# Attention in 64-row tiles, one maxima slot behind each block's scores, 16 probability slots, GpSimd normalises

## The chip, the core and the metric

The kernel runs on one core of a Trainium2 chip. The metric is the device time in microseconds, from launch to end, of one execution. Engines are named TensorE (PE), VectorE (DVE), ScalarE (ACT), GpSimd (POOL) and SyncE (SP, which only issues DMAs here). SBUF is the on-chip working memory, PSUM the memory that TensorE accumulates into.

## What is computed

The input is x of 512 channels by 4096 pixels, in float32. The attention part is the one that changes:

```
q, k, v = conv1x1(gn(x), wq), conv1x1(gn(x), wk), conv1x1(gn(x), wv)   # 8 heads of d = 64, 4096 tokens
AA   = sum(q * q, axis=-1)
sim  = -(AA[:, :, None] + AA[:, None, :] - 2 * (q @ k.T)) * d ** -0.5
attn = softmax(sim, axis=-1)
x    = x + conv1x1(attn @ v, wo)
x    = x + einsum('bchw,cd->bdhw', gn(x), tpl)                          # a 63-tap filter over the channels
```

In this program half of AA, with a minus sign, is added to q @ k.T, and ScalarE takes exp(0.25 * that). The term of AA that belongs to the query is a constant of a row and drops out of the softmax. What a row needs instead is its maximum, which is subtracted before the exponential.

## The kernel before

Three functions follow one another, each a block with its own barrier: `projections` (q, k, v and AA into scratch tensors in HBM), `attention`, and `output_and_convolution`.

**Tiles.** `attention` works through TILES = 32 tiles. A tile is a pair of heads and 512 queries. The 4096 keys of a pair are JT = 32 blocks of 128 keys, taken in STEPS = 8 steps of STEP = 4 blocks. Scores are laid out with keys on the partitions, so that a block of scores is 128 keys by 2 heads by 512 queries.

**Splitting.** q and k are held as a high and a low part in float32r, so that products are nearly exact. `score` issues two matmuls per head and block: L590 contracts 128 rows (the high and the low part of k against the high part of q, stacked), L592 contracts 67 rows (the high part of k against the low part of q, two rows for AA, one for the maximum). A block takes four matmuls of 512 columns. They write one of two slots of `scores` in PSUM. ScalarE turns a slot into a slot of `probs` (L667, PSLOTS = 8 slots).

**Adding up.** `times_v` (L600) multiplies a block of probabilities with v, in float32, both heads into different column halves of `out_ps`. The sums of the probabilities are made by adding slots: 24 of 32 blocks on GpSimd (L830), 8 on VectorE (L749). `sum_denominators` (L756) adds the two sums, `denominators` (L608) sums over partitions with a matmul with ones, `invert` (L765) takes the reciprocal in two halves out of PSUM, and `normalise` (L772) multiplies. All of these of tile t run during tile t + 1.

**Maxima.** While tile t is attended, the row maxima of tile t + 1 are found: 64 units (UNITS), each a matmul of 66 rows with queries on the partitions (L576) into one of two slots of `max_ps`, and a reduction on VectorE (L723) of 128x512 to 128x1. UNITS_OF_STEPS sets how many units a step takes (8 or 9, 4 in the last). In the stream of TensorE a unit stands behind each head's scores. At the end `turn_maxima` (L583) transposes the 128x8 maxima, `copy_maxima` (L738) takes them out of PSUM, and ScalarE's queue issues the two DMAs that put them into a row of `q_two` (L684, `load_r`). The maxima of tile 0 are found ahead of everything, with reductions of 128x1024 (L802).

**Order.** Each engine's order is written by hand, as loops per engine, with semaphores between them. In one step TensorE does the scores and units, then `times_v` for the four blocks of the step before. VectorE does the units, then one addition, then what the step has besides (denominators in step 0, reciprocals in 3 and 4, normalising in 5). A wait blocks all that stands behind it on its engine.

Of the kernel before, what the change touches and what calls it, by code (L numbers as in the profile page):

```python
# [28 lines left out]
F32 = mybir.dt.float32  # L29
# [25 lines left out]
UNITS_OF_STEPS = (8, 8, 8, 9, 9, 9, 9, 4)  # L55
PSLOTS = 8
POOL_SLOTS = (1, 2, 3, 5, 6, 7)
# [4 lines left out]
KM_DMAS, KAB_DMAS, QM_DMAS, QAB_DMAS = 4, 7, 2, 6  # L62
# [59 lines left out]
def projections(nc, x, wq_t, wk_t, wv_t, gmat_d, sel_d, q_s, k_s, v_s, aa_s):  # L122

    with ExitStack() as ctx:
# [18 lines left out]
        aa_st = sb("p1_aa_st", [HEADS, 2, 2, CH], F32R)  # L143
        gmat = sb("p1_gmat", [P, P])
# [30 lines left out]
        v_done = sem("p1_v_done")  # L175
        aa_hi_done = sem("p1_aa_hi_done")
# [22 lines left out]
        def _(sp):  # L199
# [9 lines left out]
            def store(k, slot):  # L209
                n = 2 * k + slot  # L210
                for m in range(CT):
                    for kind, dst in enumerate((q_s, k_s)):
                        sp.wait_ge(qk_lo_done, 8 * n + 2 * m + kind + 1)
                        for h in range(2):
                            sp.dma_start(dst[2 * m + h, :, :, bass.ts(n, CH)].rearrange("s c n -> c s n"),
                                         qk_st[h * D:(h + 1) * D, kind, :, :].bitcast(F32)
                                         ).then_inc(qk_stored[kind], 16)
                    sp.wait_ge(v_done, 4 * n + m + 1)
                    sp.dma_start(v_s[:, :, 4 * n + m, :].rearrange("q p d -> p q d"),
                                 v_st[:, m % 2, :].rearrange("p (q d) -> p q d", q=CT)  # L220
                                 ).then_inc(v_stored[m % 2], 16)
                sp.wait_ge(aa_lo_done, n + 1)
                sp.dma_start(aa_s[:, :, bass.ts(n, CH)], aa_st[:, slot, :, :].bitcast(F32)).then_inc(aa_stored[slot], 16)

# [3 lines left out]
            for s in range(2):  # L228
                sp.wait_ge(qk_stored[s], 32 * CT * NCH)
                sp.wait_ge(v_stored[s], 16 * CT * NCH // 2)  # L230
                sp.wait_ge(aa_stored[s], 16 * NCH // 2)

        @block.scalar
        def _(act):
# [14 lines left out]
            def evacuate(k, slot, prepare=True):  # L249
                n = 2 * k + slot  # L250
                for m in range(CT):
                    for kind in range(2):
                        p = 3 * m + kind
                        act.wait_ge(qk_ready, 8 * n + 2 * m + kind + 1)
                        wait(act, qk_stored[kind], 32 * (4 * n + m))
# [13 lines left out]
                wait(act, aa_stored[slot], 16 * k)  # L269
                nc.scalar.copy(aa_st[:, slot, 0, :], aa_ps[0:HEADS, :]).then_inc(aa_hi_done, 1)  # L270
# [135 lines left out]
def attention(nc, ident_d, q_s, k_s, v_s, aa_s, o_s):  # L406

    with ExitStack() as ctx:
# [3 lines left out]
        def sem(name):  # L412
# [47 lines left out]
        den_ready = sem("p2_den_ready")  # L460
        den_inverted = sem("p2_den_inverted")
# [12 lines left out]
        def units_of(step):  # L474
            return range(sum(UNITS_OF_STEPS[:step]), sum(UNITS_OF_STEPS[:step + 1]))

        @block.sync
        def _(sp):
            sp.dma_start(ident[:, :], ident_d).then_inc(consts_loaded, 16)

            def load_k_max(pair, c):
                for h in range(2):
                    cols = slice(c * CH, (c + 1) * CH)
                    sp.dma_start(k_max[0:D, h, cols].bitcast(F32),
                                 k_s[2 * pair + h, 0, :, cols]).then_inc(km_loaded[c], 16)
                    sp.dma_start(k_max[D:D + 2, h, cols].bitcast(F32),
                                 aa_s[2 * pair + h, :, cols]).then_inc(km_loaded[c], 16)

            def load_k_and_v(pair, c):
                cols = slice(c * CH, (c + 1) * CH)  # L490
                for h in range(2):
                    head = 2 * pair + h
                    sp.dma_start(k_one[:, h, cols].bitcast(F32),
                                 k_s[head, :, :, cols].rearrange("s c n -> (s c) n")).then_inc(kab_loaded[c], 16)
                    sp.dma_start(k_two[0:D, h, cols].bitcast(F32), k_s[head, 0, :, cols]).then_inc(kab_loaded[c], 16)
                    sp.dma_start(k_two[D:D + 2, h, cols].bitcast(F32),
                                 aa_s[head, :, cols]).then_inc(kab_loaded[c], 16)
# [3 lines left out]
            def load_q_max(pair, chunk, slot):  # L501
                for h in range(2):
                    sp.dma_start(q_max[0:D, slot, h, :].bitcast(F32),
                                 q_s[2 * pair + h, 0, :, bass.ts(chunk, CH)]).then_inc(qm_loaded[slot], 16)

            def load_q(pair, chunk, slot):
                for h in range(2):
                    head, cols = 2 * pair + h, bass.ts(chunk, CH)
                    sp.dma_start(q_one[0:D, slot, h, :].bitcast(F32),
                                 q_s[head, 0, :, cols]).then_inc(qab_loaded[slot], 16)  # L510
                    sp.dma_start(q_one[D:P, slot, h, :].bitcast(F32),
                                 q_s[head, 0, :, cols]).then_inc(qab_loaded[slot], 16)
                    sp.dma_start(q_two[0:D, slot, h, :].bitcast(F32),
                                 q_s[head, 1, :, cols]).then_inc(qab_loaded[slot], 16)

            load_q_max(0, 0, 0)
            for c in range(NCH):
                load_k_max(0, c)
            load_q(0, 0, 0)
            load_q_max(0, 1, 1)  # L520
            sp.wait_ge(k_two_set, 1)
# [3 lines left out]
            def queries_ahead(pair, t, slot, maxima=True):  # L525

                tile = NCH * pair + t


                sp.wait_ge(scores_ready, JT * tile + 1)  # L530
                if maxima:
                    load_q_max((tile + 2) // NCH, (tile + 2) % NCH, slot)
                load_q((tile + 1) // NCH, (tile + 1) % NCH, 1 - slot)

            def plain_tiles(pair):
                with sp.Fori(0, (NCH - 2) // 2, 1) as k:
                    for slot in range(2):
                        queries_ahead(pair, 2 * k + slot, slot)

            with sp.Fori(0, HEADS // 2 - 1, 1) as pair:  # L540
                plain_tiles(pair)


                tile = NCH * pair + NCH - 2
                queries_ahead(pair, NCH - 2, 0)
                for c in range(NCH):
                    sp.wait_ge(max_ready, UNITS * (tile + 1) + 8 * (c + 1))
                    load_k_max(pair + 1, c)

                tile = NCH * pair + NCH - 1  # L550
                queries_ahead(pair, NCH - 1, 1)
                for c in range(NCH):
                    sp.wait_ge(scores_ready, JT * tile + 4 * (c + 1))
                    sp.wait_ge(probs_used, JT * tile + 4 * (c + 1))
                    load_k_and_v(pair + 1, c)
            plain_tiles(HEADS // 2 - 1)
            queries_ahead(HEADS // 2 - 1, NCH - 2, 0, maxima=False)

        @block.tensor
        def _(pe):  # L560
            pe.wait_ge(consts_loaded, 16)
            pe.wait_ge(ones_set, 1)
            pe.wait_ge(q_max_set, 1)

            def maximum_unit(tile, slot, u, out, start=False):

                c, h, s = u // 8, (u % 8) // 4, u % 4
                if u == 0:
                    pe.wait_ge(qm_loaded[slot], 16 * QM_DMAS * (tile // 2 + 1))
                if u % 8 == 0:  # L570
                    pe.wait_ge(km_loaded[c], 16 * KM_DMAS * (tile // NCH + 1))
                if not start:
                    wait(pe, max_read, UNITS * (tile - 1) + u - 1)
                elif u >= 4 and u % 2 == 0:
# [632 lines left out]
```

## Time and profile before

| | us |
|---|---|
| median of 3 runs (3035.06 to 3041.2) | 3035.17 |
| the profiled execution, its own time | 3030.03 |
| its span, first to last instruction | 3028.2 |
| PE, DVE, POOL, ACT busy in the span | 2926.8, 2223.5, 2087.0, 1224.4 |
| the mean granted TensorE clock, as a share of 2.4 GHz | 0.981 |

The profile is a page about one execution and a set of views of its trace. A line of the timeline reads: start, duration, engine, line of the kernel, operation, output <- inputs, count, and in brackets how long the engine had been idle and what released it. Matmul durations overlap, since matmuls are pipelined. The distance from one start to the next is the rate.

### The profile page before, as it was taken

How to read it: one execution, taken by the hardware profiler on the slowest of the kernel's cores; microseconds unless marked ns; L12 is line 12 of the kernel's file. 1: busy time of each engine (PE TensorE's matmuls, PEld its weight loads, DVE VectorE, ACT ScalarE, POOL GpSimd, SP SyncE). 2: the span in 40 equal slices, each digit the busy share in tenths (PEclk: the TensorE clock that was granted, in tenths of full speed). 3: DMA queues.
4: the chain of work that ended last, by engine and by line, in shares of the span. 5: the costliest groups of instructions: out<-in, count | busy, mean ns of one | idle time of the engine just before them, and what ended most of it. 6: DMA issues, size and time to landing. Idle time of an engine off the chain costs nothing. (4 is left out here: it accounts for less than half of the span.)

```text
span 3028.2 us, 42885 instructions
## 1 busy us (share of the span) xinstructions
PE 2926.8 (97%) x12324; PEld 1769.6 (58%) x12324; DVE 2223.5 (73%) x2794; ACT 1224.4 (40%) x1338; POOL 2087.0 (69%) x793
## 2 busy tenths in 40 slices
PE   4999799999999999999999999999999999999797
PEld 3888455555555555555555555555555555555385
DVE  5332568887878788878788878788888888886367
ACT  2333134444444444444444444444444444444313
POOL 1111167888888888888888888888888888888603
PEclk9999689999999999999999999999999999999899
DMA  5555710000012200000123000001130000000152
GB/s 209 154 150 152 197 27 15 18 18 18 18 36 81 76 17 17 17 17 17 32 61 100 17 17 17 17 17 28 49 115 17 17 17 17 17 14 4 60 185 111
DMA packets 102616, 165.76 MB, mean 55 GB/s; under 512 B 12130, under 2 KB 29344, under 8 KB 101536
## 3 DMA queue, kind: packets, MB, share of 16 engines
q1 hardware_dynamic: 97440, 156.58, 17.6%
q10 hardware_dynamic: 5120, 8.52, 0.8%
q8 instruction: 24, 0.39, 0.1%
q14 instruction: 32, 0.26, 0.0%
HBM read 105.94 MB, written 58.98 MB: 54 GB/s over the span
## 5 line engine op out<-in xcount | busy, mean ns | idle before, releaser
L830 POOL TENSOR_TENSOR p_den_pool<-p_den_pool,p_probs 128x1024 f32<-128x1024 f32 x704 | 1924.3, 2733 | 381.8 <-ACT p_probs L667 342.5
L723 DVE TENSOR_REDUCE p_row_max<-p_max 128x1 f32<-128x512 f32 x1984 | 1368.3, 691 | 444.1 <-PE p_max L576 425.5
L667 ACT ACTIVATE p_probs<-p_scores 128x1024 f32<-128x1024 f32 x1024 | 1048.7, 1025 | 1409.5 <-PE p_scores L592 1338.8
L600 PE MATMUL p_out<-p_probs,p_v 128*64 128x512 f32 x4096 | 937.3, 600 | 0.0
L590 PE MATMUL p_scores<-p_q_one,p_k_one 128*128 128x512 f32 x2048 | 836.8, 409 | 10.4 <-issue 8.1
L592 PE MATMUL p_scores<-p_q_two,p_k_two 67*128 67x512 f32 x2048 | 815.4, 398 | 0.0
L576 PE MATMUL p_max<-p_k_max,p_q_max 66*128 66x512 f32 x1984 | 805.8, 406 | 3.9 <-DVE p_row_max L723 1.1
L600 PEld LDWEIGHTS p_out<-p_probs,p_v 128*64 128x64 f32 x4096 | 271.6, 137 | 533.6 <-issue 472.4
L590 PEld LDWEIGHTS p_scores<-p_q_one,p_k_one 128*128 128x128 f32 x2048 | 390.4, 191 | 215.3 <-issue 120.9
L576 PEld LDWEIGHTS p_max<-p_k_max,p_q_max 66*128 66x128 f32 x1984 | 375.5, 189 | 208.2 <-issue 100.6
L592 PEld LDWEIGHTS p_scores<-p_q_two,p_k_two 67*128 67x128 f32 x2048 | 391.8, 191 | 80.1
L749 DVE TENSOR_TENSOR p_den_dve<-p_den_dve,p_probs 128x1024 f32<-128x1024 f32 x192 | 278.5, 1451 | 33.7 <-ACT p_probs L667 33.7
L347 POOL TENSOR_TENSOR p_sq_lo<-p_v_and_sq,p_sq_hi 128x512 fp32r<-128x512 f32 x32 | 41.3, 1292 | 232.8 <-ACT p_sq_hi L261 232.8
L830 POOL TENSOR_TENSOR p_den_pool<-p_probs 128x1024 f32<-128x1024 f32 x32 | 75.6, 2362 | 138.4 <-ACT p_probs L667 138.4
L318 DVE SCALAR_TENSOR_TENSOR p_qk_st<-p_acc,p_qk_st 128x512 fp32r<-128x512 f32 x64 | 44.2, 691 | 161.2 <-ACT p_sq_hi L261 130.4
L765 DVE RECIPROCAL p_den_inv<-p_misc 128x256 f32<-128x256 f32 x64 | 111.9, 1749 | 1.2 <-PE p_misc L608 1.2
L380 PE MATMUL p_acc<-p_xn_hi,p_w_hi 128*128 128x512 f32 x256 | 101.5, 397 | 10.2 <-DVE p_xn_lo L306 8.9
L380 PE MATMUL p_acc<-p_xn_hi,p_w_lo 128*128 128x512 f32 x256 | 101.2, 395 | 0.0
L380 PE MATMUL p_acc<-p_xn_lo,p_w_hi 128*128 128x512 f32 x256 | 101.1, 395 | 0.0
L772 DVE TENSOR_TENSOR p_out_norm<-p_out_raw,p_den_inv 128x512 f32<-128x512 f32 x32 | 89.1, 2784 | 0.0
L756 DVE TENSOR_TENSOR p_den_sum<-p_den_dve,p_den_pool 128x1024 f32<-128x1024 f32 x32 | 80.0, 2501 | 12.3 <-POOL p_den_pool L830 12.3
L1085 POOL TENSOR_SCALAR p_o_raw<-p_y,p_mean 128x512 f32<-128x512 f32 x8 | 15.1, 1890 | 103.6 <-DVE p_minus_mean L1040 103.6
(109 smaller groups left out, 1409.4 us busy)
## 6 DMA issues: line engine op xcount, KB each, us to landing
q_scratch<-p_qk_st SPq DMA_DIRECT2D x64, 256.0 KB, 3.3
k_scratch<-p_qk_st SPq DMA_DIRECT2D x64, 256.0 KB, 3.8
p_q_one<-q_scratch SPq DMA_DIRECT2D x128, 128.0 KB, 2.9
p_k_one<-k_scratch SPq DMA_DIRECT2D x64, 256.0 KB
p_x<-x_in SPq DMA_DIRECT2D x8, 1024.0 KB, 12.3
v_scratch<-p_v_and_sq SPq DMA_DIRECT2D x32, 256.0 KB, 3.4
p_q_max<-q_scratch SPq DMA_DIRECT2D x64, 128.0 KB, 2.9
p_k_max<-k_scratch SPq DMA_DIRECT2D x64, 128.0 KB
```

Source lines behind the costliest of these rows:

```text
L380: last = nc.tensor.matmul(acc[:, p % 4, :], stationary, moving, start=(i == 0), stop=(i == 3 * CT - 1))
L576: nc.tensor.matmul(out, q_max[:, slot, h, s * P:(s + 1) * P], k_max[:, h, c * CH:(c + 1) * CH], start=True, stop=True).then_inc(max_ready, 1)
L590: nc.tensor.matmul(scores[:, jt % 2, h, :], k_one[:, h, keys], q_one[:, slot, h, :], start=True, stop=False)
L592: last = nc.tensor.matmul(scores[:, jt % 2, h, :], k_two[:, h, keys], q_two[:, slot, h, :], start=False, stop=True)
L600: last = nc.tensor.matmul(out_ps[h * D:(h + 1) * D, :], v_sb[:, jt, h * D:(h + 1) * D], probs[:, jt % PSLOTS, h, :], start=(jt == 0), stop ...
L667: nc.scalar.activation(probs[:, jt % PSLOTS, :, :], scores[:, jt % 2, :, :], ACT.Exp, scale=0.25).then_inc(probs_ready, 1)
L723: nc.vector.tensor_reduce(row_max[:, 4 * h + s, c:c + 1], max_ps[:, u % 2, :], AX.X, ALU.max).then_inc(max_read, 1)
L749: nc.vector.tensor_tensor(den_dve[:, :, :], before, probs[:, jt % PSLOTS, :, :], ALU.add).then_inc(dve_added, 1)
L756: nc.vector.tensor_tensor(den_sum[:, :, :], den_dve[:, :, :], den_pool[:, slot, :, :], ALU.add).then_inc(den_summed, 1)
L765: nc.vector.reciprocal(den_inv[:, cols], misc_ps[:, cols]).then_inc(den_inverted, 1)
L772: nc.vector.tensor_tensor(out_norm[:, slot, :], out_raw[:, :], den_inv[:, :], ALU.mult).then_inc(normalised, 1)
L830: nc.gpsimd.tensor_tensor(den_pool[:, slot, :, :], before, probs[:, jt % PSLOTS, :, :], ALU.add).then_inc(pool_added, 1)
```

## The change

1. **Operands.** The scratch tensors of q and k get 128 partitions for a pair of heads, head h in rows 64h to 64h + 63. High and low parts lie side by side in `k_hl` and `q_hl`. AA, the ones and the maxima are in `k_ext` and `q_ext`, of the same shape, zero where nothing stands. A block's scores are now four rounds: three products (k high with q high, k low with q high, k high with q low) and the extra rows. A round is two matmuls of 64 rows, one per head, on different row halves and in different PSUM banks.
2. **Maxima.** Keys are on the partitions here too. A matmul of 64 rows (L595) gives keys by queries, VectorE adds the key's own AA from `aa_col` and keeps a running maximum in `run_max` (L772). A pair of these (both heads) stands behind each block's scores but the first of a step, and one behind the step. The results go through a ring of three PSUM banks, which the denominators (use 24 of a tile) and the turned maxima (use 61) share. Chunk 0 of tile t + 2 is done in the last step of tile t.
3. **Turning.** In step 6 VectorE transposes `run_max` in blocks of 32x32 (L794) and reduces (L799). TensorE turns the result with a negated identity (L625), VectorE reduces again (L808).
4. **Queues.** SyncE issues the maxima's DMAs (`load_r`) and the stores of the output, ScalarE issues none. q and k are stored by one DMA where there were two, and loads are merged too. `aa_col` is loaded element by element, 64 DMAs of 512 elements.
5. **Slots.** `probs` has 16 slots, and the additions are still 24 blocks to GpSimd and 8 to VectorE. The denominators are added up in step 1, not step 0.
6. **Denominators.** ScalarE copies them out of the ring to `den_raw`, and VectorE's reciprocal reads that.
7. **Normalising** is GpSimd's, behind its addition of block 26.
8. `projections` stores AA once more as plain float32, with one copy more on ScalarE per chunk.

The core of the diff:

```diff
+RING = 3
+DEN_USE, TURN_USE = 24, 61
+TURN_BEFORE = 9
+MAXIMA_BEFORE = (4, 8, 12)
-PSLOTS = 8
-POOL_SLOTS = (1, 2, 3, 5, 6, 7)
+PSLOTS = 16
+POOL_SLOTS = (1, 2, 3, 5, 6, 7, 9, 10, 11, 13, 14, 15)
+NORMALISE_AFTER = 26
...
+            def bank_free(tile, use, start):
+                before = use - RING
+                if before == DEN_USE:
+                    if not start:
+                        pe.wait_ge(den_copied, tile)
+                elif before == TURN_USE:
+                    pe.wait_ge(r_copied, tile + 2)
+                else:
+                    wait(pe, max_read, UNITS * tile + 9 + before - (before > DEN_USE) - (before > TURN_USE))
...
-                nc.tensor.matmul(scores[:, jt % 2, h, :], k_one[:, h, keys], q_one[:, slot, h, :],
-                                 start=True, stop=False)
-                last = nc.tensor.matmul(scores[:, jt % 2, h, :], k_two[:, h, keys], q_two[:, slot, h, :],
-                                        start=False, stop=True)
+                for h in range(2):
+                    rows = slice(h * D, (h + 1) * D)
+                    weight = k_ext[rows, keys] if term == 3 else k_hl[rows, term % 2, keys]
+                    moving = q_ext[rows, slot, :] if term == 3 else q_hl[rows, slot, term // 2, :]
+                    last = nc.tensor.matmul(scores[:, jt % 2, h, :], weight, moving,
+                                            start=(term == 0), stop=(term == 3))
...
-                nc.vector.tensor_reduce(row_max[:, 4 * h + s, c:c + 1], max_ps[:, u % 2, :], AX.X,
-                                        ALU.max).then_inc(max_read, 1)
+                return nc.vector.scalar_tensor_tensor(out=run_max[:, h, :], in0=scored, scalar=own,
+                                                      in1=run_max[:, h, :], op0=ALU.add, op1=ALU.max)
...
+                nc.vector.transpose(run_turned[:, :, :].rearrange("p h n -> p (h n)"),
+                                    run_max[:, :, :].rearrange("p h n -> p (h n)")).then_inc(max_turned, 1)
...
-                nc.vector.reciprocal(den_inv[:, cols], misc_ps[:, cols]).then_inc(den_inverted, 1)
+                nc.vector.reciprocal(den_inv[:, cols], den_raw[:, cols]).then_inc(den_inverted, 1)
...
-                    if step == 5 and not start:
-                        normalise(tile - 1, before)
...
+                    if jt == NORMALISE_AFTER and tile:
+                        normalise(tile - 1)
```

TensorE, one block's scores and what stands behind them, before. `p_scores` is the slot of scores, `p_max` the slot of a unit of the maxima:

```order
L590 MATMUL p_scores<-p_q_one,p_k_one 128x512
L592 MATMUL p_scores<-p_q_two,p_k_two 128x512
L576 MATMUL p_max<-p_k_max,p_q_max 128x512
L590 MATMUL p_scores<-p_q_one,p_k_one 128x512
L592 MATMUL p_scores<-p_q_two,p_k_two 128x512
L576 MATMUL p_max<-p_k_max,p_q_max 128x512
```

And now, from the middle of a step to its end (`p_ring` is the ring of three banks):

```order
L638 MATMUL p_scores<-p_q_hl,p_k_hl 128x512 x6
L638 MATMUL p_scores<-p_q_ext,p_k_ext 128x512 x2
L595 MATMUL p_ring<-p_q_max,p_k_max 128x512 x2
L638 MATMUL p_scores<-p_q_hl,p_k_hl 128x512 x6
L638 MATMUL p_scores<-p_q_ext,p_k_ext 128x512 x2
L595 MATMUL p_ring<-p_q_max,p_k_max 128x512 x2
L646 MATMUL p_out<-p_probs,p_v 64x512 x8
```

Six instructions of 128 or 66 rows have become ten of 64 rows.

VectorE, from the denominators to the normalising of one tile, before:

```order
L756 TENSOR_TENSOR p_den_sum<-p_den_dve,p_den_pool 128x1024
L723 TENSOR_REDUCE p_row_max<-p_max 128x1 x8
L749 TENSOR_TENSOR p_den_dve<-p_probs 128x1024
L723 TENSOR_REDUCE p_row_max<-p_max 128x1 x8
L749 TENSOR_TENSOR p_den_dve<-p_den_dve,p_probs 128x1024
L723 TENSOR_REDUCE p_row_max<-p_max 128x1 x8
L749 TENSOR_TENSOR p_den_dve<-p_den_dve,p_probs 128x1024
L765 RECIPROCAL p_den_inv<-p_misc 128x256
```

And now:

```order
L772 SCALAR_TENSOR_TENSOR p_run_max<-p_ring,p_aa_col,p_run_max 128x512 x16
L827 TENSOR_TENSOR p_den_sum<-p_den_dve,p_den_pool 128x1024
L820 TENSOR_TENSOR p_den_dve<-p_probs 128x1024
L772 SCALAR_TENSOR_TENSOR p_run_max<-p_ring,p_aa_col,p_run_max 128x512 x8
L820 TENSOR_TENSOR p_den_dve<-p_den_dve,p_probs 128x1024
L772 SCALAR_TENSOR_TENSOR p_run_max<-p_ring,p_aa_col,p_run_max 128x512 x8
L820 TENSOR_TENSOR p_den_dve<-p_den_dve,p_probs 128x1024
L836 RECIPROCAL p_den_inv<-p_den_raw 128x256
```

The denominators' sum has moved from step 0, where it stood alone, to step 1, where an addition follows it directly.

VectorE, steps 6 and 7 of a tile, now:

```order
L794 STREAM_TRANSPOSE p_run_turned<-p_run_max 128x1024
L799 TENSOR_REDUCE p_part_max<-p_run_turned 128x32
L820 TENSOR_TENSOR p_den_dve<-p_den_dve,p_probs 128x1024
L771 TENSOR_SCALAR p_run_max<-p_ring,p_aa_col 128x512 x2
L772 SCALAR_TENSOR_TENSOR p_run_max<-p_ring,p_aa_col,p_run_max 128x512 x2
L808 TENSOR_REDUCE p_r_row<-p_ring 32x32
```

Transposition and reduction have come in ahead of step 6's addition, and the copy of the turned maxima stands between the units of step 7.

## Rows read from the trace of the kernel before

**Rows 1.** Windows, one tile: window, us, busy by engine, clock, DMA.
```profile
1627.00:1704.27 77.27, 77.16 (x327) 44.36 (x327) 62.17 (x77) 33.19 (x33) 62.74 (x24) 1.00 0.16 45
```

**Rows 2.** Timeline of ACT: the output copies of tiles 1, 2, 30 and 31.
```profile
557.02 0.58 ACT L674 COPY p_out_raw<-p_out 128x512 f32<-128x512 f32 x1
634.27 0.58 ACT L674 COPY p_out_raw<-p_out 128x512 f32<-128x512 f32 x1
...
2795.69 0.58 ACT L674 COPY p_out_raw<-p_out 128x512 f32<-128x512 f32 x1
2854.26 0.59 ACT L674 COPY p_out_raw<-p_out 128x512 f32<-128x512 f32 x1 [6.00 <-PE p_out L600]
```

**Rows 3.** Timeline of PE: one step of 24 rounds, then the next step's start.
```profile
1626.74 0.50 PE L590 MATMUL p_scores<-p_q_one,p_k_one 128*128 128x512 f32 x1
1627.08 0.39 PE L592 MATMUL p_scores<-p_q_two,p_k_two 67*128 67x512 f32 x1
...
1632.21 0.40 PE L576 MATMUL p_max<-p_k_max,p_q_max 66*128 66x512 f32 x1
1632.54 3.65 PE L600 MATMUL p_out<-p_probs,p_v 128*64 128x512 f32 x16
1636.13 0.50 PE L590 MATMUL p_scores<-p_q_one,p_k_one 128*128 128x512 f32 x1
```

**Rows 4.** Timeline of PE in the last stage: 32-row matmuls (L1144, L1146), then 128-row ones.
```profile
2994.96 0.39 PE L1144 MATMUL p_acc<-p_o_lo,p_taps_hi 32*128 32x512 f32 x1
2994.96 0.39 PE L1146 MATMUL p_acc<-p_o_lo,p_taps_hi 32*128 32x512 f32 x1
...
2995.19 0.39 PE L1144 MATMUL p_acc<-p_o_lo,p_taps_hi 32*128 32x512 f32 x1
2995.20 0.38 PE L1146 MATMUL p_acc<-p_o_lo,p_taps_hi 32*128 32x512 f32 x1
```

**Rows 5.** Timeline of PE: the turning of the maxima between scores.
```profile
1621.85 0.40 PE L592 MATMUL p_scores<-p_q_two,p_k_two 67*128 67x512 f32 x1
1622.18 0.39 PE L583 MATMUL p_misc<-p_ident,p_r_col 128*8 128x128 f32 x2
1622.50 0.50 PE L590 MATMUL p_scores<-p_q_one,p_k_one 128*128 128x512 f32 x1
```

**Rows 6.** Timeline of VectorE in attention, and (last line) in the last stage.
```profile
1605.49 2.85 DVE L772 TENSOR_TENSOR p_out_norm<-p_out_raw,p_den_inv 128x512 f32<-128x512 f32 x1
...
1622.91 2.16 DVE L749 TENSOR_TENSOR p_den_dve<-p_den_dve,p_probs 128x1024 f32<-128x1024 f32 x1
...
1633.26 2.61 DVE L756 TENSOR_TENSOR p_den_sum<-p_den_dve,p_den_pool 128x1024 f32<-128x1024 f32 x1
...
2991.61 2.48 DVE L1055 TENSOR_TENSOR p_x_res<-p_acc,p_y 128x512 f32<-128x512 f32 x4 [0.29 <-PE p_acc L1146]
```

**Rows 7.** By line: engine, operation, count, duration ns min/median/max, first and last start.
```profile
L830 POOL TENSOR_TENSOR p_den_pool<-p_den_pool,p_probs x704: 2355/2398/3450, 394.3 to 2852.3; 128x1024 f32<-128x1024 f32 x176
...
L347 POOL TENSOR_TENSOR p_sq_lo<-p_v_and_sq,p_sq_hi x32: 1275/1292/1300, 50.8 to 317.3; 128x512 fp32r<-128x512 f32 x32
...
L318 DVE SCALAR_TENSOR_TENSOR p_qk_st<-p_acc,p_qk_st x64: 680/692/693, 50.9 to 319.0; 128x512 fp32r<-128x512 f32 x64
...
L765 DVE RECIPROCAL p_den_inv<-p_misc x64: 1694/1750/1758, 503.3 to 2859.3; 128x256 f32<-128x256 f32 x64
...
L1046 DVE SCALAR_TENSOR_TENSOR p_o_lo<-p_y,p_mean,p_o_hi x21: 739/1175/1785, 2973.5 to 3015.2; 128x512 fp32r<-128x512 f32 x21
```

**Rows 8.** Timeline, projections: one VectorE and one GpSimd operation that overlap.
```profile
101.96 0.69 DVE L318 SCALAR_TENSOR_TENSOR p_qk_st<-p_acc,p_qk_st 128x512 fp32r<-128x512 f32 x1 [1.14 <-ACT p_sq_hi L261]
102.00 1.29 POOL L347 TENSOR_TENSOR p_sq_lo<-p_v_and_sq,p_sq_hi 128x512 fp32r<-128x512 f32 x1 [7.32 <-ACT p_sq_hi L261]
```

**Rows 9.** Timeline, start of attention: the first and the last of tile 0's maxima.
```profile
333.04 2.36 DVE L802 TENSOR_REDUCE p_row_max<-p_scores 128x2 f32<-128x1024 f32 x2 [4.65 <-PE p_scores L576]
371.59 2.36 DVE L802 TENSOR_REDUCE p_row_max<-p_scores 128x2 f32<-128x1024 f32 x2 [0.18 <-PE p_scores L576]
```

More of the change, by code:

```diff
@@ L535, in plain_tiles @@
[L535 to L555, printed above, removed]
@@ L556, in _ @@
-            plain_tiles(HEADS // 2 - 1)
-            queries_ahead(HEADS // 2 - 1, NCH - 2, 0, maxima=False)
+                if tile + 1 < TILES:
+                    load_q((tile + 1) // NCH, (tile + 1) % NCH, 1 - slot)
+                if tile >= 2:
+                    store(tile - 2)
+                if t == NCH - 2 and pair + 1 < HEADS // 2:
+                    for c in range(NCH):
+                        sp.wait_ge(max_read, taken_through(tile + 1, c, 3, 1))
+                        load_k_max(pair + 1, c)
@@ new lines, in _ @@
+                if t == NCH - 1 and pair + 1 < HEADS // 2:
+                    for c in range(NCH):
+                        if c == NCH - 2:
+                            load_r(tile + 1)
+                        sp.wait_ge(scores_ready, JT * tile + 4 * (c + 1))
+                        sp.wait_ge(probs_used, JT * tile + 4 * (c + 1))
+                        load_k_and_v(pair + 1, c)
+                elif tile + 1 < TILES:
+                    load_r(tile + 1)
+            store(TILES - 2)
+            store(TILES - 1)
@@ L562, in _ @@
             pe.wait_ge(ones_set, 1)
[L563 to L574, printed above, removed]
-                    pe.wait_ge(first_max_read, u // 2 - 1)
-                nc.tensor.matmul(out, q_max[:, slot, h, s * P:(s + 1) * P],
-                                 k_max[:, h, c * CH:(c + 1) * CH], start=True, stop=True).then_inc(max_ready, 1)
@@ L687, in attend, with copy_denominators @@
-            def attend(tile, slot, start=False, maxima=True):
+            def copy_denominators(tile):
+                act.wait_ge(den_ready, tile + 1)
+                wait(act, den_inverted, 2 * tile)
+                nc.scalar.copy(den_raw[:, :], ring[:, DEN_USE % RING, :]).then_inc(den_copied, 1)
+            def attend(tile, start=False):
                 for jt in range(JT):
                     exponentials(tile, jt, start)
-                    if jt == JT - 2 and maxima:
-                        load_r(tile + 1, 1 - slot)
@@ new lines, in maxima @@
+            def maxima(ahead, c, blocks=range(4)):
+                for s in blocks:
+                    for h in range(2):
+                        taken = taken_through(ahead, c, s, h)
+                        dve.wait_ge(max_ready, taken)
+                        if c == 0 and s == 0:
+                            dve.wait_ge(max_turned, ahead)
+                        else:
+                            dve.wait_ge(max_read, taken - 2)
+                        maximum(c, s, h, ring[:, use_of(c, s, h) % RING, :]).then_inc(max_read, 1)
```

382 lines of the change are left out of this document (220 added, 162 removed).

## The prediction, made before the changed kernel ran

> **What bounds the kernel now.** The first view is the window of one tile [rows 1]: of 77.27 us TensorE is busy 77.16, VectorE 62.17, GpSimd 62.74, ScalarE 33.19, at the full clock. The distance of two output copies says the same, 77.25 us [rows 2]. Attention's tiles are nearly all of the time, and TensorE sets their pace.
>
> The second view is TensorE's timeline over one step [rows 3]. From 1627.08 to 1632.21 there are 22 distances, so a round of 512 columns takes 0.233 us. The round that begins a step takes 0.34 (its pipe is empty). From the last round to the first v matmul it is 0.33, and the v part takes 3.59. So a step of 24 rounds is 0.34 + 22 x 0.233 + 0.33 + 3.59 = 9.39 us, as the rows have it. Three steps have 24 rounds, four 25, the last 20: 28.2 + 38.5 + 8.5 = 75.1. The denominators' pair costs one v pair, a quarter of 3.44 (3.65 less a tail of about 0.2), so 0.86. Turning the maxima adds 0.65 - 0.23 = 0.42 [rows 5] and a restart of 0.10. That makes 76.5; the 0.8 that are left are short waits for slots.
>
> The third view is VectorE's and GpSimd's timeline, for who gets in whose way. Operations with two inputs in SBUF exclude each other on these engines: an addition of VectorE took 2.16 us where GpSimd had begun just before it, normalising 512 columns took 2.85, and the denominators' sum 2.61 [rows 6]. GpSimd's addition is 2.36 alone and up to 3.45 when it waits [rows 7]. That will matter once a step is shorter.
>
> **TensorE's side of the change.** A block took 4 rounds for scores and on average 2 for maxima. It will take 4 + 1, if two 64-row matmuls on different row halves run side by side. The nearest rows are the 32-row matmuls of the last stage: two on different rows and banks start together, 0.00 and 0.01 us apart, and the next two follow 0.23 later, with their own weights of 128 columns each [rows 4]. I take 0.233 for a pair. The other bound is 0.466, no overlap at all, as 64 rows themselves are nowhere in this trace.
>
> A step then has 20 rounds: 0.34 + 18 x 0.233 + 0.33 + 3.59 = 8.45 us. Eight are 67.6, with 0.86 for denominators and 0.52 for turning 69.0, with 0.4 of the old short waits 69.4. This is the floor, 7.9 us below today. ScalarE's new copies and the DMA issues that it loses lie beside this, as it is busy 43% of a tile [rows 1].
>
> TensorE changes its tiling as often as now, twice a step. What the change of form costs is in the 0.33 and 0.34 above. The Trainium skill's page TensorEngine Tiling (Array Packing), section Tiling Modes, says that a change of tiling mode drains TensorE, which speaks against mixing 64-row scores with 128-row v matmuls. The rows already hold such a change in each step and price both ends at about 0.1 us over a round, so that by the rule as by the rows the step stays 8.45.
>
> **VectorE's side.** It still takes 64 pieces of 128x512 per tile from PSUM, now as add-and-max with one more input in SBUF. The same form in the projections takes 692 ns at most 693 [rows 7], and its start beside GpSimd at 101.96 shows that neither is held up [rows 8]: one input in SBUF and one in PSUM stay out of GpSimd's way. Back to back, four such operations took 2.48 us [rows 6], a pitch of (2.48 - 0.69) / 3 = 0.60. New is the per-partition operand (`aa_col`). The only such form in a full width has both inputs in SBUF and takes 0.739 at least, 1.785 at most beside GpSimd [rows 7], so the piece's bounds are 0.69 and 0.74; I take 0.69, since the row of the nearest form and place says so.
>
> Now the ring. A pair needs two banks of three, so pair n waits until the first half of pair n - 1 has been read. Within a step: pair 0 starts at 0.34 + 3 x 0.233 = 1.04, VectorE begins 0.4 later, at 1.47, and reads at a pitch of 0.60. Pair 2 wants the third piece read, 1.47 + 1.2 + 0.69 = 3.36, TensorE gets there at 3.37. Pair 3 wants the fifth, about 4.6; TensorE gets there at 4.54 or with a restart of 0.1 at 4.67. So the ring costs some 0.2 a step, 1.6 a tile: 71.0.
>
> VectorE's last piece ends at about 6.5, and the next step's first piece comes at 8.65 + 1.47 = 10.1. Between them are 3.6 us for everything else, and what goes beyond holds up TensorE in full. An addition takes 1.13 (the pitch to its successor), 0 to 2.3 us more if GpSimd is in its 2.36; with GpSimd busy four fifths of the time I take 0.9. By steps:
> - Steps 0, 2, 5: at most one addition, 2.0. Nothing is late.
> - Step 1: the sum, 0.9 + 1.13, and behind it an addition, before which GpSimd, which has been waiting, takes its turn, 2.3 + 1.13. Together 5.4, late 1.8. Today the sum stands alone in step 0.
> - Steps 3 and 4: an addition and a reciprocal of 1.75 [rows 7], 3.8 on average. Late perhaps 0.35 each, as the wait is 0 or up to 2.3.
> - Step 6: the transposition and the reduction of 128x1024 are in no row; a reduction of that size has 1.14 in the pair of 2.36 [rows 9] (2.36 - 1.22), which I take for each, 2.2 us as the upper bound for the transposition. With the addition 4.3, late 0.7.
> - Step 7: the small reduction stands between pieces and is short; turning gives TensorE's 0.52, counted.
>
> Sum: 71.0 + 1.8 + 0.7 + 0.7 = **74.2 us** a tile, 3.1 less than now. Normalising has left VectorE (2.85 in step 5), which had cost TensorE only a short wait.
>
> **GpSimd's side.** 23 additions of 2.36 to 2.39 are 55, VectorE's exclusive time 8 x 1.1 = 9, normalising 1.3 (the 128x512 form [rows 7]): 65. That is under 74 and does not bind; it would from 65 on. With 16 slots ScalarE waits for GpSimd no more, worth at most part of the 0.8 above. Normalising behind block 26 waits for reciprocals of step 4, long done. SyncE's `load_r` is queued behind loads of the next tiles, but their waits are over by step 7, and it has about 4 us from the copy to the fourth round of the next tile, against some 3 for such a DMA.
>
> **Ends.** The first maxima take VectorE 371.59 + 2.36 - 333.04 = 40.9 us in 32 reductions [rows 9]. In 64 pieces at 0.60 it is 39. Behind them come the transposition, a reduction and four pieces, 2.3 + 2.4, which stand before the copy, so 3 to 5 us more until tile 0 starts: +5 with the small loads of `aa_col`. The clock is at 1.2 GHz there in both. The last tile took 58.6 us between copies [rows 2], without maxima, so its rounds do not fall; behind it a copy and GpSimd's 1.3 in place of VectorE's 0.7 are new: +3. The projections are bound by TensorE, their extra copies lie beside it: 0.
>
> **Sum.** 31 x 3.1 = 95 less, 8 more: 3030 - 95 + 8 = 2943 for the profiled execution. The median of the runs is 5 above it, so **2948**.
>
> **Rivals.**
> 1. *VectorE keeps up.* If additions seldom meet GpSimd, as most today do not, and the ring costs nothing, a tile is 69.4: 3035 - 31 x 7.9 + 8 = 2798. For it: today's steps run nearly without waits. Against: the step has become 0.9 us shorter and step 1 holds two exclusive operations.
> 2. *VectorE's leftover work takes TensorE's place, slower.* The place is the end of steps 1, 3, 4 and 6. If each exclusive operation meets a GpSimd one just begun, lateness is 3.3 + 1.7 + 1.7 + 2.2 = 8.9, a tile 79.9, the time 3035 + 31 x 2.6 + 8 = 3124. It decides from a lateness of 6.3 us a tile (77.3 - 71.0). For it: GpSimd's work is denser in a shorter tile, and the reciprocal, now from SBUF to SBUF, may join the excluded ones: 2.3 us more in each of steps 3 and 4, with which about half of the bad cases suffice. The Trainium skill's page SBUF — State Buffer, section SBUF: two separate sides, says that a VectorE operation in a 2-port mode shuts out GpSimd too. A reciprocal from SBUF could be one; no row here shows it.
> 3. *The piece is longer.* With 0.05 more per piece, five of them lie on the ring's path and three behind: 0.25 a step on TensorE, 2.0 a tile, and the spare time shrinks by 0.15 in four steps: 74.2 + 2.0 + 0.6 = 76.8, so 3035 - 31 x 0.5 + 8 = 3028.
> 4. *The change doesn't do what it says: pairs run one after the other.* Then 20 rounds more a step, 20 x 0.233 x 8 = 37 us a tile: about 3035 + 31 x 29 = 3930. Against it: the pairs of [rows 4].
>
> **How the numbers follow.** My forecast has 0.45, rival 1 0.17, rival 2 0.18, rival 3 0.15, rival 4 0.05. A measurement of this kernel tells 0.2% (6 us) from no change. Faster: 0.45 + 0.17 + most of rival 3, 0.73. Same: 0.06, from rival 3 and the edge of rival 2. Slower: 0.21. The range leaves out rival 4, the outer part of rival 1 and that of rival 2: 2810 to 3095.
>
> **What would show it.** Two 64-row matmuls starting within 0.01 us and the next pair 0.23 later: else rival 4. A step of 20 rounds of 8.5 to 8.7, and longer steps where VectorE is late: step 1's lateness must appear as TensorE's wait for `run_max` in step 2. The piece at 0.69 and pitch 0.60: else rival 3. `den_sum` at 2 to 2.6 with an addition of over 3 behind it, and reciprocals at 1.75: longer ones are rival 2. Tiles of 74; GpSimd busy about 65 of them. I am wrong altogether if a wait that I took for covered, `load_r` on SyncE's queue above all, stops TensorE at each tile's first block.

## The result, and the profile after

The changed kernel took **3060.26 us** (median of 4 runs, 3058.06 to 3060.87). The kernel before, beside it on the same chip, took 3035.9 (3035.06 to 3041.2). The ratio is 1.0075, with a 95% interval of 1.0058 to 1.0093: 0.75% slower. The forecast was 2948, 3% faster. The time came out 112 us above it and on the other side of the kernel before.

The page of the profile, its first part and the groups that matter (line, engine, operation, tiles, count, busy us, mean ns, idle before and its releaser):

```profile
span 3059.1 us, 50911 instructions
...
PE 2834.0 (93%) x16420; PEld 1582.0 (52%) x16420; DVE 2399.0 (78%) x2825; ACT 1248.7 (41%) x1378; POOL 2078.8 (68%) x829
...
L772 DVE SCALAR_TENSOR_TENSOR p_run_max<-p_ring,p_aa_col,p_run_max 128x512 f32<-128x512 f32 x1922 | 1314.4, 744 | 316.2 <-PE p_ring L595 315.4
...
L595 PE MATMUL p_ring<-p_q_max,p_k_max 64*128 64x512 f32 x1984 | 478.4, 476 | 115.8 <-DVE p_run_max L772 101.9
...
L820 DVE TENSOR_TENSOR p_den_dve<-p_den_dve,p_probs 128x1024 f32<-128x1024 f32 x192 | 416.6, 2170 | 36.6 <-ACT p_probs L732 36.6
...
L836 DVE RECIPROCAL p_den_inv<-p_den_raw 128x256 f32<-128x256 f32 x64 | 111.3, 1740 | 2.8 <-ACT p_den_raw L744 2.8
L827 DVE TENSOR_TENSOR p_den_sum<-p_den_dve,p_den_pool 128x1024 f32<-128x1024 f32 x32 | 93.8, 2932 | 17.2 <-POOL p_den_pool L904 9.8
L820 DVE TENSOR_TENSOR p_den_dve<-p_probs 128x1024 f32<-128x1024 f32 x32 | 96.9, 3029 | 11.0 <-ACT p_probs L732 5.7
```

TensorE is busy 93% of the span: the matmuls of its maxima (L595) wait for VectorE's pieces (L772), which take 744 ns. VectorE's sum and the addition behind it take 2932 and 3029 ns. The reciprocals from SBUF take 1740, as those from PSUM did [rows 7].

ScalarE's output copies give the length of a tile, as in [rows 2] (here of tiles 0, 1, 30 and 31):

```profile
467.77 0.58 ACT L739 COPY p_out_raw<-p_out 128x512 f32<-128x512 f32 x1
...
546.57 0.58 ACT L739 COPY p_out_raw<-p_out 128x512 f32<-128x512 f32 x1
...
2821.74 0.58 ACT L739 COPY p_out_raw<-p_out 128x512 f32<-128x512 f32 x1
...
2880.75 0.59 ACT L739 COPY p_out_raw<-p_out 128x512 f32<-128x512 f32 x1 [5.92 <-PE p_out L646]
```

The mean is (2821.74 - 467.77) / 30 = 78.47 us, where [rows 2] had 77.25 (77.24 over the same 30 tiles). So 30 tiles cost 37 us more. The last tile took 59.0 (58.6 before).

**A plain step** of 20 rounds is what the change was made of. Timeline of TensorE (start, us, what), as [rows 3]:

```profile
1615.28 0.97 PE L638 MATMUL p_scores<-p_q_hl,p_k_hl 64*128 64x512 f32 x6
1616.09 0.39 PE L638 MATMUL p_scores<-p_q_ext,p_k_ext 64*128 64x512 f32 x2
1616.32 0.40 PE L595 MATMUL p_ring<-p_q_max,p_k_max 64*128 64x512 f32 x2
1616.55 0.85 PE L638 MATMUL p_scores<-p_q_hl,p_k_hl 64*128 64x512 f32 x6
1617.23 0.39 PE L638 MATMUL p_scores<-p_q_ext,p_k_ext 64*128 64x512 f32 x2
1617.55 0.50 PE L595 MATMUL p_ring<-p_q_max,p_k_max 64*128 64x512 f32 x2
1617.89 0.84 PE L638 MATMUL p_scores<-p_q_hl,p_k_hl 64*128 64x512 f32 x6
1618.57 0.39 PE L638 MATMUL p_scores<-p_q_ext,p_k_ext 64*128 64x512 f32 x2
1618.90 0.50 PE L595 MATMUL p_ring<-p_q_max,p_k_max 64*128 64x512 f32 x2
...
1620.24 0.50 PE L595 MATMUL p_ring<-p_q_max,p_k_max 64*128 64x512 f32 x2
1620.67 3.65 PE L646 MATMUL p_out<-p_probs,p_v 128*64 128x512 f32 x16
```

Two matmuls ("x2") do pass in one round: the pair at 1616.32 is followed 0.23 us later. But from pair to pair it is 1.23, 1.35 and 1.34 us where five rounds are 1.17, and 0.43 from the last pair to v where 0.33 was priced. The next step begins at 1624.26, so this one took 8.98 (8.97 is usual), against a floor of 8.45.

**Step 2** holds the rest. VectorE's timeline, then TensorE's:

```profile
1649.39 0.74 DVE L772 SCALAR_TENSOR_TENSOR p_run_max<-p_ring,p_aa_col,p_run_max 128x512 f32<-128x512 f32 x1
1650.05 3.07 DVE L827 TENSOR_TENSOR p_den_sum<-p_den_dve,p_den_pool 128x1024 f32<-128x1024 f32 x1
1653.32 3.13 DVE L820 TENSOR_TENSOR p_den_dve<-p_probs 128x1024 f32<-128x1024 f32 x1 [0.20 <-DVE p_den_sum L827]
1656.37 2.08 DVE L772 SCALAR_TENSOR_TENSOR p_run_max<-p_ring,p_aa_col,p_run_max 128x512 f32<-128x512 f32 x3
...
1657.16 0.50 PE L595 MATMUL p_ring<-p_q_max,p_k_max 64*128 64x512 f32 x2 [2.62 <-DVE p_run_max L772]
1657.50 1.31 PE L638 MATMUL p_scores<-p_q_hl,p_k_hl 64*128 64x512 f32 x6
1658.60 0.63 PE L638 MATMUL p_scores<-p_q_ext,p_k_ext 64*128 64x512 f32 x2
```

The sum and the addition each hold their wait for GpSimd inside their own duration, 6.3 us from the start of the first to the end of the second. TensorE stands still for 2.62 us before the second pair. And behind the stall its six score matmuls, three rounds, take 1.10 (1657.50 to 1658.60) where they took 0.68 in the plain step.

The windows of step 2 in two neighbouring tiles, and of the stretch behind the stall (window, us; busy of PE, PEld, DVE, ACT, POOL; granted clock; DMA share, GB/s):

```profile
1575.19:1587.72 12.53, 9.92 (x64) 4.86 (x62) 10.99 (x11) 4.11 (x4) 10.68 (x4) 1.00 0.21 65
1652.20:1665.91 13.71, 11.09 (x62) 6.14 (x60) 10.66 (x11) 4.10 (x4) 11.25 (x4) 0.88 0.01 2
1657.70:1661.11 3.41, 3.41 (x18) 2.70 (x16) 2.82 (x5) 1.02 (x1) 1.57 (x2) 0.50 0.02 5
```

The same stall stands in both steps. In the first one the clock stays at 2.4 GHz, and the step takes 12.53 us. In the second one it is 1.2 GHz for a stretch right behind the stall, and the step takes 13.71: 1.18 more. Between 480 and 2757 us, 27 stretches at 1.2 GHz stand in the trace, for 30 tiles, most of them 78.5 us apart and 3.41 us long, in the place of step 2; the kernel before has none between 408 and 2858.

The mean length in us of TensorE's eight steps, each from the first score behind one v part to the next one's, over some 20 tiles from the middle of each trace (the kernels of the last four rows are those of the experiments; before's steps hold 24, 24, 24, 25, 25, 25, 25 and 20 + turning in an order of their own):

```
step              0      1      2      3      4      5      6      7    tile
before         9.16   9.40   9.41  10.27   9.74   9.64   9.64  10.01   77.27
after          9.17   8.97  13.62   8.97   9.65   8.97   8.97  10.20   78.51
a_sum_step0    9.25   8.96   9.82   8.97   9.64   8.97   8.96  10.26   74.84
b_fill_stall   9.05   8.97  12.78   8.97   9.64   8.97   8.97  10.20   77.55
c_immediate    9.07   8.81  13.46   8.78   9.69   8.78   8.79  10.27   77.66
d_spread       9.18   9.05  14.22   8.81  10.45  10.46   8.89  10.74   81.80
```

So the change did shorten most steps: apart from step 2 the tile lost 2.97 us. Step 2 alone grew by 4.21.

### The profile page after: what moved, and what is told of

Its sections match the earlier page's. It is cut to its first block and busy times, and to the rows that moved or that the text cites. A ratio compares the mean times of both kernels' runs of the same rounds, so it can differ in the third digit from the quotient of the medians.

```text
span 3059.1 us, 50911 instructions
## 1 busy us (share of the span) xinstructions
PE 2834.0 (93%) x16420; PEld 1582.0 (52%) x16420; DVE 2399.0 (78%) x2825; ACT 1248.7 (41%) x1378; POOL 2078.8 (68%) x829
## 5 line engine op out<-in xcount | busy, mean ns | idle before, releaser
L772 DVE SCALAR_TENSOR_TENSOR p_run_max<-p_ring,p_aa_col,p_run_max 128x512 f32<-128x512 f32 x1922 | 1314.4, 744 | 316.2 <-PE p_ring L595 315.4
L638 PE MATMUL p_scores<-p_q_hl,p_k_hl 64*128 64x512 f32 x6144 | 946.6, 411 | 9.5 <-issue 6.6
L638 PEld LDWEIGHTS p_scores<-p_q_hl,p_k_hl 64*128 64x128 f32 x6144 | 579.9, 191 | 314.0 <-issue 219.6
L595 PE MATMUL p_ring<-p_q_max,p_k_max 64*128 64x512 f32 x1984 | 478.4, 476 | 115.8 <-DVE p_run_max L772 101.9
L820 DVE TENSOR_TENSOR p_den_dve<-p_den_dve,p_probs 128x1024 f32<-128x1024 f32 x192 | 416.6, 2170 | 36.6 <-ACT p_probs L732 36.6
L638 PE MATMUL p_scores<-p_q_ext,p_k_ext 64*128 64x512 f32 x2048 | 413.7, 396 | 0.0
L595 PEld LDWEIGHTS p_ring<-p_q_max,p_k_max 64*128 64x128 f32 x1984 | 197.5, 190 | 382.9 <-DVE p_run_max L772 335.4
L638 PEld LDWEIGHTS p_scores<-p_q_ext,p_k_ext 64*128 64x128 f32 x2048 | 202.0, 190 | 43.4
L836 DVE RECIPROCAL p_den_inv<-p_den_raw 128x256 f32<-128x256 f32 x64 | 111.3, 1740 | 2.8 <-ACT p_den_raw L744 2.8
L827 DVE TENSOR_TENSOR p_den_sum<-p_den_dve,p_den_pool 128x1024 f32<-128x1024 f32 x32 | 93.8, 2932 | 17.2 <-POOL p_den_pool L904 9.8
L820 DVE TENSOR_TENSOR p_den_dve<-p_probs 128x1024 f32<-128x1024 f32 x32 | 96.9, 3029 | 11.0 <-ACT p_probs L732 5.7
```

The source lines that it names most:

```text
L595: return nc.tensor.matmul(out, k_max[rows, jt * P:(jt + 1) * P], q_max[rows, slot, :], start=True, stop=True)
L638: last = nc.tensor.matmul(scores[:, jt % 2, h, :], weight, moving, start=(term == 0), stop=(term == 3))
L772: return nc.vector.scalar_tensor_tensor(out=run_max[:, h, :], in0=scored, scalar=own, in1=run_max[:, h, :], op0=ALU.add, op1=ALU.max)
L820: nc.vector.tensor_tensor(den_dve[:, :, :], before, probs[:, jt % PSLOTS, :, :], ALU.add).then_inc(dve_added, 1)
L827: nc.vector.tensor_tensor(den_sum[:, :, :], den_dve[:, :, :], den_pool[:, slot, :, :], ALU.add).then_inc(den_summed, 1)
L836: nc.vector.reciprocal(den_inv[:, cols], den_raw[:, cols]).then_inc(den_inverted, 1)
```

## The experiments

All four are edits of the changed kernel, timed in 3 rounds. They share 19 runs of the kernel before, with a median of 3037.95 us; each ratio is to it.

**The sum back in step 0.** The one part of the change that puts two excluded operations in one step is undone.

```diff
-                    if step == 1 and not start:
+                    if step == 0 and not start:
                         sum_denominators(tile - 1, 1 - slot)
```

> The denominators' sum goes back from step 1 to step 0 on VectorE; nothing else changes. Theory 1 (two operations that exclude GpSimd in one step make VectorE late; TensorE then stands still 3.0 us in step 2, and the clock falls behind it): the stall goes, and with it the stretches at 1.2 GHz; 3.0 + 1.5 us less a tile, less the 0.5 or so that single late additions still cost: tile 78.5 -> about 74.5, time 3060 - 31 x 4 = about 2935. Rival (the lateness only moves to step 1, since the sum still meets GpSimd): tile 77.5 to 78.5, time 3030 to 3060. Rival (the clock falls for another reason than the stall): tile 76, time about 2980, the stretches at 1.2 GHz still there.

Measured: 2949.34 us (2947.05 to 2949.95), ratio 0.9714 (0.9694 to 0.9734). That is 111 us less than the changed kernel, and faster than both kernels. Timeline of VectorE over steps 0 and 1, and the windows of TensorE's steps 0, 1 and 2:

```profile
1579.47 5.45 DVE L772 SCALAR_TENSOR_TENSOR p_run_max<-p_ring,p_aa_col,p_run_max 128x512 f32<-128x512 f32 x8 [1.24 <-PE p_ring L595]
1584.84 1.63 DVE L827 TENSOR_TENSOR p_den_sum<-p_den_dve,p_den_pool 128x1024 f32<-128x1024 f32 x1
1588.45 5.43 DVE L772 SCALAR_TENSOR_TENSOR p_run_max<-p_ring,p_aa_col,p_run_max 128x512 f32<-128x512 f32 x8 [1.98 <-PE p_ring L595]
1593.80 3.06 DVE L820 TENSOR_TENSOR p_den_dve<-p_probs 128x1024 f32<-128x1024 f32 x1
1597.41 5.44 DVE L772 SCALAR_TENSOR_TENSOR p_run_max<-p_ring,p_aa_col,p_run_max 128x512 f32<-128x512 f32 x8 [0.55 <-PE p_ring L595]
```
```profile
1577.93:1586.99 9.06, 9.05 (x58) 4.61 (x56) 7.30 (x10) 4.11 (x4) 6.40 (x3) 1.00 0.31 90
1586.99:1595.96 8.97, 8.97 (x59) 4.61 (x58) 7.51 (x9) 4.49 (x5) 6.51 (x4) 1.00 0.66 205
1595.96:1605.78 9.82, 9.82 (x62) 4.90 (x60) 9.07 (x10) 4.11 (x4) 9.06 (x4) 1.00 0.01 3
```

Step 0 has no addition of VectorE. The sum, which took 3.07 in step 1, takes 1.63 here, and behind it VectorE has 1.98 us to spare. Step 1 keeps its addition of 3.06, and 0.55 are left. So neither holds up TensorE in the step behind it: step 1 is 8.97 and step 2 is 9.82, a plain step and the denominators' 0.86. No stretch at 1.2 GHz is left between 480 and 2757, where there were 27 (the granted clock is 1.00 from 386 to 2772). The tile of 74.84 lies 0.34 above theory 1's 74.5, and the time 14 us above its 2935. The rival that the lateness only moves is refuted, and so is the one that the clock falls for another reason than the stall.

**The stall filled.** TensorE works where it stood still; VectorE stays as late.

```diff
+                        if maxima and step == 2 and i == MAXIMA_BEFORE[1] and not start:
+                            jt = STEP * step + i // 4
+                            pe.wait_ge(probs_ready, JT * tile + jt - 1)
+                            for fill in range(12):
+                                for h in range(2):
+                                    rows = slice(h * D, (h + 1) * D)
+                                    nc.tensor.matmul(scores[:, jt % 2, h, :], k_hl[rows, 0, jt * P:(jt + 1) * P],
+                                                     q_hl[rows, slot, 0, :], start=True, stop=True)
                         if maxima and i in MAXIMA_BEFORE:
```

> In step 2, before the second pair of maxima, TensorE repeats a score round 12 times (2.8 us at full clock) in place of standing still; the scores are then computed as before, so only the time of TensorE's idleness is filled. Theory 1 (the clock falls because TensorE stood still): no stretch at 1.2 GHz, 1.5 us less a tile, 3060 - 31 x 1.5 = about 3014. Rival (the clock falls for another reason, or its cost is hidden behind VectorE): unchanged, 3055 to 3065, or longer by some of the fill where VectorE would have let TensorE on earlier.

Measured: 3031.22 us (3029.4 to 3034.26), ratio 0.9982 (0.9971 to 0.9993). Timeline of TensorE in step 2, and the window of that step:

```profile
1641.06 3.03 PE L676 MATMUL p_scores<-p_q_hl,p_k_hl 64*128 64x512 f32 x24
1643.91 0.40 PE L595 MATMUL p_ring<-p_q_max,p_k_max 64*128 64x512 f32 x2
1644.14 0.86 PE L638 MATMUL p_scores<-p_q_hl,p_k_hl 64*128 64x512 f32 x6
```
```profile
1638.57:1651.38 12.81, 12.69 (x88) 7.31 (x86) 11.01 (x11) 4.11 (x4) 10.75 (x4) 1.00 0.01 2
```

The sum and the additions last as long as before the fill (the first addition 3.14 in place of 3.13), but there is no stretch at 1.2 GHz between 480 and 2757, and the three rounds behind the fill take 0.68 again. So the idleness, not VectorE's lateness as such, brings the low clock. 29 us came back, where 46 were expected. The expectation counted a full stretch's delay in each tile at 1.5; the steps without and with one differ by 1.18, some tiles have none, and the fill itself is too long by 12.78 - 12.53 = 0.25 us. Most of the stall, 2.7 us a tile, is still there under the fill, as it should be.

**The piece with a constant in place of the column.** It leaves the keys' own term out of the maxima.

```diff
-                return nc.vector.scalar_tensor_tensor(out=run_max[:, h, :], in0=scored, scalar=own,
+                return nc.vector.scalar_tensor_tensor(out=run_max[:, h, :], in0=scored, scalar=0.0,
```

> The add-and-max of the pieces takes the constant 0.0 in place of the per-partition column; it leaves the keys' own term out of the maxima. Theory (the column costs 0.05 us a piece): mean 744 -> 692 ns, pitch 0.67 -> 0.60, step of 20 rounds 8.97 -> 8.65 to 8.7, tile about 2.4 shorter, time about 2985. Rival (the length comes from the ring in PSUM or from the second SBUF input, not from the column): 744 ns and 3060 as before.

Measured: 3027.15 us (3024.64 to 3029.81), ratio 0.9967 (0.9957 to 0.9978). The group of the page, and TensorE's pairs in a plain step:

```profile
L772 DVE SCALAR_TENSOR_TENSOR p_run_max<-p_ring,p_run_max 128x512 f32<-128x512 f32 x1922 | 1231.5, 685 | 307.4 <-PE p_ring L595 300.9
...
L820 DVE TENSOR_TENSOR p_den_dve<-p_den_dve,p_probs 128x1024 f32<-128x1024 f32 x192 | 472.1, 2459 | 36.8 <-ACT p_probs L732 36.8
```
```profile
1649.07 0.40 PE L595 MATMUL p_ring<-p_q_max,p_k_max 64*128 64x512 f32 x2
...
1650.24 0.50 PE L595 MATMUL p_ring<-p_q_max,p_k_max 64*128 64x512 f32 x2
...
1651.54 0.48 PE L595 MATMUL p_ring<-p_q_max,p_k_max 64*128 64x512 f32 x2
...
1652.80 0.50 PE L595 MATMUL p_ring<-p_q_max,p_k_max 64*128 64x512 f32 x2
```

The duration is as expected: 744 -> 685 ns. The column costs 0.06 us a piece, and the usual pitch goes from 0.67 to 0.61. The time is not as expected: 33 us came, not 75. The pairs stand 1.17, 1.30 and 1.26 us apart, so the ring still holds TensorE, and a plain step is 8.78, not 8.65. And only the plain steps became shorter: steps 2, 4 and 7, where VectorE is late, stayed at 13.5, 9.7 and 10.3. VectorE reached its additions sooner, but these then took 2459 ns in place of 2170: it waited for GpSimd instead. (Step 2's mean of 13.46 also has fewer stretches at 1.2 GHz in it, 21 between 480 and 2757 where the changed kernel has 27.)

**The pairs spread out.**

```diff
-MAXIMA_BEFORE = (4, 8, 12)
+MAXIMA_BEFORE = (1, 6, 11)
```

> The pairs of maxima stand before rounds 1, 6 and 11 of a step and at its end, in place of 4, 8 and 12 and the end: 6 rounds (1.40 us) from pair to pair, more than VectorE's two pieces at a pitch of 0.67 (1.34). Theory (three banks and a pair every 5 rounds, 1.17 us, make TensorE wait for VectorE at pairs 1 to 3): the plain step of 20 rounds goes from 8.97 to 8.5, tile 3 us shorter, time about 2965. Rival (VectorE's late work at the end of each step now meets the first pair 0.7 us sooner): the gain is eaten in steps 2, 4, 5 and 7, time 3020 to 3060.

Measured: 3156.7 us (3154.88 to 3159.5), ratio 1.0402 (1.038 to 1.0425), 96 us slower than the changed kernel. Both the theory and its rival expected a shorter time. VectorE's timeline, and the TensorE pair that waits for it in step 2 of another tile:

```profile
1648.98 3.22 DVE L820 TENSOR_TENSOR p_den_dve<-p_den_dve,p_probs 128x1024 f32<-128x1024 f32 x1
...
1659.43 3.23 DVE L820 TENSOR_TENSOR p_den_dve<-p_den_dve,p_probs 128x1024 f32<-128x1024 f32 x1
```
```profile
1623.82 0.50 PE L595 MATMUL p_ring<-p_q_max,p_k_max 64*128 64x512 f32 x2 [3.20 <-DVE p_run_max L772]
```
```profile
PEld p_scores L638 <- ACT p_probs L732: 129.8, 319, 0.8
```

(The last line is from the view of waits: who waited for whom, us in total, times, longest.) The plain steps came down only to 8.81 to 9.05, as the scores now wait for ScalarE 319 times, 130 us in all (17 times and 8 us in the changed kernel). And the first pair comes 0.7 us sooner after the v part, which VectorE's late work needs: steps 4 and 5 went from 9.65 and 8.97 to 10.45 and 10.46, and VectorE's additions from 2170 ns to 2797 (the page). The rival's place was right (steps 2, 4, 5 and 7 are the longer ones), but it let the loss only eat the gain. Here the spare time behind the v part was worth more than an even distance of the pairs.

## Why the prediction was wrong

- **TensorE's floor: right.** Two 64-row matmuls pass in one round, and the next pair follows 0.23 us later; rival 4 is false. The v part takes 3.59 (1620.67 to 1624.26) and the round behind it 0.34, both as before, so the change between 64 and 128 rows costs nothing beyond what the steps before had.
- **The ring: mis-sized.** "The ring costs 0.2 a step" was 0.52, or 4.2 us a tile in place of 1.6. Two causes. The piece was taken at the lower bound, 0.69 and pitch 0.60; it is 0.744 and 0.67, so two pieces (1.34) take longer than five rounds (1.17). That was the upper bound from [rows 7] and rival 3. The run with the constant prices it at 0.19 a step. The same run shows the other half: with a piece close to the forecast's (685 ns, pitch 0.61) the step is still 8.78, 0.33 over the floor. Three of its four pairs wait, and behind a pair that waited the next round comes after 0.34 in place of 0.23 (above: 1617.55 to 1617.89, but 1616.32 to 1616.55). Three times 0.11 is 0.33; the forecast had one such restart. Of the 0.4 of old short waits, which the sum kept, none is left. On balance +2.1 a tile.
- **Step 1's leftover: the step was named rightly, the size was not.** It was priced at 5.4 us and 1.8 late; it was 6.3 and TensorE's step 2 is 12.53 - 9.82 = 2.7 longer. The miss is the sum. The addition behind it was priced at 2.3 + 1.13 = 3.4 and takes 3.13, but the sum was priced at 0.9 + 1.13 = 2.0, with an average wait, though [rows 6] had it at 2.61; it takes 3.07. +0.9. An average was the wrong tool, as these waits hardly vary from tile to tile. The seven additions of a tile (steps 1 to 7, mean us over 25 tiles; their spread over tiles is 0.1 or less, but for step 2's) take:

```
step          1     2     3     4     5     6     7
before      1.22  1.21  1.21  1.22  1.21  1.21  2.21
after       3.13  1.58  2.82  2.08  2.75  1.46  2.50
d_spread    3.11  2.44  3.22  3.22  3.22  1.94  2.97
```

- **The clock: missing altogether.** No step of the sum let TensorE's clock fall behind the stall. It cost 13.62 - 12.53 = 1.1 us a tile, and the filled stall took it away. The stall and the clock together are 3.8 us a tile (13.62 - 9.82), of which the forecast had 1.8. That is the sum's place, and the experiment that undid it gave 111 us. The clock alone does not make the loss: with the stall filled the tile is 77.55, no better than before.
- **The other late steps: about right.** Forecast 0.35 + 0.35 + 0.7 = 1.4; measured 0.68 (step 4), 0 (step 5), 10.20 - 8.97 - 0.52 = 0.71 (step 7) and 0.20 (step 0) = 1.6. The reciprocal from SBUF does not wait for GpSimd (1740 ns each time, with an addition of GpSimd beside most of them), so this part of rival 2 is false. The Trainium skill's page SBUF — State Buffer, section SBUF: two separate sides, which was weighed there, is borne out for the operations with two inputs in SBUF, and a reciprocal with one is not among them in any of these traces.
- **The sum again:** 74.2 + 2.1 + 0.9 + 1.1 + 0.2 = 78.5, the tile that was measured.
- **Ends: +8 forecast, -6 measured.** The first output copy is at 467.77, against 478.43 in the kernel before, 10.7 sooner, where +5 was forecast. The first maxima end at 375.15 (373.95 before), and the first exponential is at 384.98 (385.50 before), but the clock is at 2.4 GHz from 388 and not only from 408. Behind the last copy 178.3 us follow, against 173.9, and the last tile takes 0.4 more, where +3 was forecast for both. So -10.7 + 36.7 + 0.4 + 4.4 = 30.8, the spans' difference of 3059.1 - 3028.2. From before's timeline of ScalarE:

```profile
385.50 1.02 ACT L667 ACTIVATE p_probs<-p_scores 128x1024 f32<-128x1024 f32 x1 [7.11 <-PE p_scores L592]
...
478.43 0.58 ACT L674 COPY p_out_raw<-p_out 128x512 f32<-128x512 f32 x1
```

Of the rivals, the second came nearest in kind (VectorE's leftover takes TensorE's place, at a lateness beyond 6.3 a tile), and its place was among those named, the end of step 1. But VectorE's lateness is only 2.7 + 1.6 = 4.3 a tile, short of the 6.3 at which that rival decides. The tile is 78.5 - 71.0 = 7.5 over, as 2.1 from the ring (rival 3's mechanism) and 1.1 from the clock (nobody's) stand beside it. Without the stall and the low clock the kernel is faster, at 2949.

That this last number is the forecast's is chance in part. The forecast had the stall in it at 1.8, and too little for the ring: two misses of 2 us a tile that nearly cancel once the stall is gone. What is left, 74.84 against 74.2 or 20 us in all, is made up by the ends, which cost some 15 us less than forecast.

**What stays open.** Whether 16 slots are better than 8, and normalising on GpSimd better than on VectorE, was not tried, nor was the sum in step 1 of the kernel before (which would tell how much of the stall comes from the shorter step). The constant was tried only with the sum in step 1, where the late steps gained nothing from it. With the sum in step 0 six steps are not late, so it should give 6 x 0.19 = 1.1 us a tile; that is argued, not shown. Why an addition takes 3.22 in the run with the pairs spread out and 2.08 to 2.82 in the changed kernel was read from the traces, not tested. Why some tiles keep the full clock through the same stall isn't settled by these runs.

## What to carry to other kernels

When an engine is made faster, look for the one stage in which its partner has two operations that shut out a third engine, as one such stage can cost all that the others gain. Do not price what they wait with an average: in a loop that repeats, each operation met the other engine at nearly the same point every time, so the wait has to be followed through the order of that stage, and a shorter step changes it (1.2 us became 1.5 to 3.1 in steps 1 to 6 here). Moving one line (the sum from step 1 to step 0, where VectorE had no addition) was worth 111 us, 3.6%. A stall of TensorE can cost more than its length, as rounds at half the clock may follow it (2.7 and 1.1 us a tile here). Price both, and test the two apart by filling the stall with work whose result is overwritten.

## What the runs showed of the hardware

- A stall of TensorE of 2.6 us within work that is otherwise dense was followed by a stretch at 1.2 GHz, in 27 of 30 tiles; in the kernel before and with the stall filled there was none. In the run with the sum in step 0 TensorE was idle for 1.28 us at most between 386 and 2757, and there was none either.
- The per-partition operand of the add-and-max costs 0.06 us at 128x512 with PSUM and SBUF inputs: 744 against 685 ns.
- Two 64-row matmuls on different row halves and in different PSUM banks mostly start 0.00 or 0.01 us apart, and the next two follow 0.23 later, with 512 columns each.
- An addition of VectorE with both inputs in SBUF takes 1.22 us alone and up to 3.4 beside GpSimd's; the add-and-max, with one input in PSUM, stays at 744 ns, and the reciprocal from SBUF at 1740.
- The transposition of 128x1024 takes 1.25 us and the reduction behind it 1.22:

```profile
375.15 1.25 DVE L794 STREAM_TRANSPOSE p_run_turned<-p_run_max 128x1024 f32<-128x1024 f32 x1
376.43 1.22 DVE L799 TENSOR_REDUCE p_part_max<-p_run_turned 128x32 f32<-128x1024 f32 x1
```
